# Order of loads, stores and splits around an output projection

**Trace summary.** The page is one execution under the profiler, slowest core; times in us unless marked ns, Lnnn a source line. Parts: engine busy times, 40 slices in busy tenths (PEclk is TensorE's granted clock), DMA queues, the critical chain, the costliest instruction groups (busy, mean ns, idle before and its releaser), DMA issues.

```text
span 2041.1 us, 29104 instructions
## 1 busy us (share of the span) xinstructions
PE 1961.6 (96%) x10376; PEld 1597.5 (78%) x10376; DVE 1352.0 (66%) x1879; ACT 974.5 (48%) x1278; POOL 161.7 (8%) x92
## 2 busy tenths in 40 slices
PE   8999999999987998989999999999899999999997
PEld 6878888788866776778888887888678888888885
DVE  3234676676657875687777778566887777776446
ACT  4235665665655751544444455322644444455222
POOL 0001111111203221000000002000000000002000
PEclk9999999999998998999999999999999999999999
DMA  6459469669667449311111111744511111114222
GB/s 198 144 184 254 143 175 235 198 168 242 189 181 196 150 145 283 134 62 59 44 62 49 54 62 43 258 140 146 187 62 57 46 62 46 56 41 153 73 74 94
DMA packets 211151, 262.61 MB, mean 129 GB/s; under 512 B 107792, under 2 KB 165264, under 8 KB 207120
## 3 DMA queue, kind: packets, MB, share of 16 engines
q1 hardware_dynamic: 211088, 261.77, 42.1%
HBM read 198.82 MB, written 62.91 MB: 128 GB/s over the span
## 4 chain that ended last, share of the span: by engine, by line
PE 84%; DVE 6%; DMA 3%; SPq 3%; issue 3%; ACT 2%; POOL 0%; DVEq 0%; ACTq 0%; POOLq 0%
PE bank L2062 40%; PE tile_ps L841 23%; PE bank L2103 16%; PE bank L1144 3%; SPq L385 1%; DMA x_tok<-in_x 1%; PE pv_ps L864 1%; PE scores_ps L853 1%; DMA x<-o_scratch 1%; DVE v_diag L719 1%; SPq L412 1%; SPq L402 1%; DMA w_raw<-in_w_qkv 0%; DVE x_lo L704 0%; DMA x1t_scratch<-x_tok 0%
## 5 line engine op out<-in xcount | busy, mean ns | idle before, releaser
L841 PE MATMUL tile_ps<-x_hi,w_hi 128*128 128x512 f32 x768 | 303.0, 395 | 9.6 <-DVE x_lo L704 9.4
L841 PE MATMUL tile_ps<-x_lo,w_hi 128*128 128x512 f32 x768 | 300.1, 391 | 0.0
L841 PE MATMUL tile_ps<-x_hi,w_lo 128*128 128x512 f32 x768 | 299.9, 390 | 0.0
L709 DVE TENSOR_TENSOR w_lo<-w_raw,w_hi 128x1024 fp32r<-128x1024 f32 x96 | 123.7, 1289 | 235.6 <-ACT w_hi L568 234.4
L2103 PE MATMUL bank<-inner,down_hi 128*128 128x512 f32 x704 | 226.8, 394 | 1.3 <-DVE down_lo L1660 1.3
L2103 PE MATMUL bank<-inner,down_lo 128*128 128x512 f32 x672 | 215.4, 392 | 0.0
L2062 PE MATMUL bank<-s_hi,t_hi 128*128 128x512 f32 x504 | 199.7, 396 | 7.3 <-issue 3.8
L2062 PE MATMUL bank<-s_hi,t_lo 128*128 128x512 f32 x504 | 198.2, 393 | 0.0
L2062 PE MATMUL bank<-s_lo,t_hi 128*128 128x512 f32 x504 | 196.7, 390 | 0.0
L841 PEld LDWEIGHTS tile_ps<-x_hi,w_hi 128*128 128x128 f32 x768 | 144.8, 189 | 44.6 <-DVE w_lo L709 7.7
L841 PEld LDWEIGHTS tile_ps<-x_hi,w_lo 128*128 128x128 f32 x768 | 144.9, 189 | 30.5
(11 more groups left out here) (175 smaller groups left out, 3731.7 us busy)
## 6 DMA issues: line engine op xcount, KB each, us to landing
w_raw<-in_w_qkv SPq DMA_DIRECT2D x96, 512.0 KB, 4.0
pair_raw<-in_w_gu SPq DMA_DIRECT2D x84, 512.0 KB, 4.2
qkv_scratch<-stage SPq DMA_DIRECT2D x96, 256.0 KB, 3.2
down_raw<-in_w_d SPq DMA_DIRECT2D x32, 704.0 KB, 4.1
q_in<-qkv_scratch SPq DMA_DIRECT2D x32, 256.0 KB, 6.1
k_in<-qkv_scratch SPq DMA_DIRECT2D x32, 256.0 KB, 9.0
v_in<-qkv_scratch SPq DMA_DIRECT2D x32, 256.0 KB, 11.7
o_scratch<-o_out SPq DMA_DIRECT2D x16, 512.0 KB, 8.5
```

The costliest lines, as they stand in the source:

```text
L709: nc.vector.tensor_tensor(w_lo[s][:], w_raw[s][:], w_hi[s][:].bitcast(F32), ALU.subtract).then_inc(w_ready[s], 1)
L841: last = nc.tensor.matmul(tile_ps[s][:], w[s][:, k, :], x[:, k, :], start=(k == 0 and n == 0), stop=(k == KT - 1 and n == 2))
```

**Timings so far.**

| | before |
|---|---|
| time, median of 3 | 2046.41 us |
| lowest to highest | 2042.82 to 2046.48 us |
| the profiled execution | 2042.9 us |
| its span | 2041.1 us |
| TensorE busy | 1961.6 us (96%) |
| VectorE busy | 1352.0 us (66%) |
| ScalarE busy | 974.5 us (48%) |
| mean granted clock of TensorE | 0.985 |

**Task.**

```python
def attn(x):                                   # H = 32 heads, D = 32
    q, k, v = ((x @ W.T + b).reshape(B, S, H, D) for W, b in ((Wq, bq), (Wk, bk), (Wv, bv)))
    s = einsum('bshd,bsgd->bshg', q, k) * inv_sqrt_d
    s = where(s > 0.001, s, -inf)
    out = einsum('bshg,bsgd->bshd', softmax(s), v).reshape(B, S, Hd)
    return out @ Wo.T + bo
x = layernorm(x + attn(x))
x = layernorm(x + ffn(x))                      # gate, up, silu, trunc to int8, down, trunc to int8
```

**Change tried.** The first 128 token rows are asked for before the last v tile is stored, the next 128 ahead of both halves of q, k and v. The store of the third chunk's o goes behind the load of the o tile for step 4. In the last step the split of tile 10 goes ahead of other work on ScalarE and VectorE, and the last batch's o is turned and copied ahead of the normalisation. The loads of the o tiles 12 and 13 go ahead of the store of the last x1t and of the first x blocks.

```diff
--- before.py
+++ after.py
@@ -370,9 +370,9 @@
             sp.wait_ge(w_ready[s], 1)
             sp.dma_start(w_raw[s][:], w_qkv[s * KT + 1]).then_inc(w_in[s], 16)
 
-        def iteration(chunk, it, load_tile):
-
-            for s in range(SLOTS):
+        def iteration(chunk, it, load_tile, slots=range(SLOTS)):
+
+            for s in slots:
                 row = at(sp, (it - ITERS * chunk) * P + s * HID)
                 tile = qkv_dram[chunk, :, bass.ds(row, P), :].rearrange("b p t -> p b t")
                 weights = None if load_tile is None else at(sp, load_tile + s * KT)
@@ -453,33 +453,44 @@
             load_wo(k)
         sp.wait_ge(w_ready[2], QKV_ITERS)
         load_o(2, 0, o_raw[0])
-        iteration(CHUNKS - 1, QKV_ITERS - 1, None)
-
+
+        def load_first_x(u):
+            sp.dma_start(x_tok[u][:], x[u * P:(u + 1) * P, :]).then_inc(x_tok_in[u], 16)
+
+        iteration(CHUNKS - 1, QKV_ITERS - 1, None, (0, 1))
+        sp.wait_ge(tile_done[1], QKV_ITERS)
+        load_first_x(0)
+        iteration(CHUNKS - 1, QKV_ITERS - 1, None, (2,))
         for s in range(SLOTS):
             sp.wait_ge(tile_done[s], QKV_ITERS)
         for k in range(2, 6):
             load_wo(k)
+        load_first_x(1)
         load_half(CHUNKS - 1, 0)
-        for u in range(2):
-            sp.dma_start(x_tok[u][:], x[u * P:(u + 1) * P, :]).then_inc(x_tok_in[u], 16)
         load_half(CHUNKS - 1, 1)
 
-        def finish_tile(t, u, more):
+        def store_rows(t, u):
             row = at(sp, t * P)
+            normed_at = at(sp, (t + 1) * NORM_STEPS)
+            sp.wait_ge(norm_step, normed_at)
+            sp.dma_start(x1_dram[bass.ds(row, P), :], y_tok[u][:]).then_inc(x1_stored[u], 16)
+
+        def store_turned(t, u):
+            tile_no = at(sp, t + 0)
+            sp.wait_ge(x1t_copied, t + 1)
+            sp.dma_start(x1t_dram[tile_no], x1t[u]).then_inc(x1t_stored[u], 16)
+
+        def finish_tile(t, u, more, behind_o=None):
             next_row = at(sp, t * P + 2 * P)
-            tile_no = at(sp, t + 0)
-            normed_at = at(sp, (t + 1) * NORM_STEPS)
             stored_at = at(sp, (t // 2) * 16 + 16) if isinstance(t, int) else at(sp, (t + 2 - u) * 8)
             if more and not (isinstance(t, int) and t == 0):
 
                 sp.wait_ge(o_ready, t + 1)
                 load_o(t + 2, u, o_raw[u])
-
-            sp.wait_ge(norm_step, normed_at)
-            sp.dma_start(x1_dram[bass.ds(row, P), :], y_tok[u][:]).then_inc(x1_stored[u], 16)
-
-            sp.wait_ge(x1t_copied, t + 1)
-            sp.dma_start(x1t_dram[tile_no], x1t[u]).then_inc(x1t_stored[u], 16)
+            if behind_o:
+                behind_o()
+            store_rows(t, u)
+            store_turned(t, u)
             if more:
 
                 sp.wait_ge(x1t_stored[u], stored_at)
@@ -490,9 +501,9 @@
                 finish_tile(i * 2 + u, u, True)
         finish_tile(0, 0, True)
         finish_tile(1, 1, True)
-
-        store_o(CHUNKS - 2)
-        loop(sp, 1, EARLY // 2 - 2, pair)
+        finish_tile(2, 0, True, lambda: store_o(CHUNKS - 2))
+        finish_tile(3, 1, True)
+        loop(sp, 2, EARLY // 2 - 3, pair)
 
         sp.wait_ge(q_packed, ATT_BATCHES)
         sp.wait_ge(o_stored, 64 * (CHUNKS - 1))
@@ -502,7 +513,12 @@
         sp.wait_ge(x1t_stored[0], 16 * EARLY // 2)
         start["load_x"](sp, 0)
         store_o(CHUNKS - 1, hand["last_o_stored"])
-        finish_tile(EARLY - 1, 1, False)
+        store_rows(EARLY - 1, 1)
+        sp.wait_ge(hand["last_o_stored"], 16)
+        start["load_next_o"](sp, 0, 0)
+        store_turned(EARLY - 1, 1)
+        sp.wait_ge(o_stored, 64 * CHUNKS - 16)
+        start["load_next_o"](sp, 0, 1)
         sp.wait_ge(x1t_stored[1], 16 * EARLY // 2)
         start["load_x"](sp, 1)
 
@@ -686,14 +702,15 @@
                 split_o(t + 1, 1 - u)
             if not isinstance(t, int) or t > 0:
                 take_x1t(t - 1, 1 - u)
+            if last:
+                start["split_hi"](act, 0)
             copy_o(b - 1)
             if last:
-                start["split_hi"](act, 0)
+                copy_o(b)
 
             act.wait_ge(norm_step, t * NORM_STEPS + 5)
             nc.scalar.activation(root[:], moments[:, 1:2], ACT.Sqrt, bias=eps[:]).then_inc(root_ready, 1)
         tail(act, step)
-        copy_o(ATT_BATCHES - 1)
         take_x1t(EARLY - 1, 1)
         start["split_hi"](act, 1)
 
@@ -821,15 +838,17 @@
             split_wo(n)
 
         def step(t, u, last):
-            softmax(t + TAIL, split_last_wo if isinstance(t, int) and t == 0 else None)
+            if last:
+                softmax(t + TAIL, lambda: start["split_lo"](dve, 0))
+            else:
+                softmax(t + TAIL, split_last_wo if isinstance(t, int) and t == 0 else None)
             turn_o(t + TAIL - 1)
             if last:
-                start["split_lo"](dve, 0)
+                turn_o(t + TAIL)
             else:
                 split_o(t + 1, 1 - u)
             norm(t, u)
         tail(dve, step)
-        turn_o(ATT_BATCHES - 1)
 
     def tensor(pe):
         def tile(s, new_x, chunk):
@@ -1237,11 +1256,7 @@
 
         sp.wait_ge(hand["o_copied"], ATT_BATCHES)
         load_x_op(0, "a11")
-        sp.wait_ge(hand["last_o_stored"], 16)
-        load_next_o(sp, 0, 0)
         load_half_x("a21", made["s3"], sums_in[0])
-        sp.wait_ge(hand["o_stored"], 64 * CHUNKS - 16)
-        load_next_o(sp, 0, 1)
         load_half_x("a22", made["s1"], sums_in[1])
         load_x_op(0, "a12")
         for u in range(2):
```

**Effect.** The kernel now needs 1.1% less time.

| | before | after |
|---|---|---|
| time, median | 2045.83 us (4 runs) | 2021.88 us (4 runs) |
| lowest to highest | 2042.82 to 2046.48 us | 2019.73 to 2025.18 us |
| the profiled execution, its span | 2042.9 us, 2041.1 us | 2019.73 us, 2017.9 us |
| TensorE busy | 1961.6 us (96%) | 1955.0 us (97%) |
| VectorE busy | 1352.0 us (66%) | 1357.1 us (67%) |

The ratio is 0.9894, 95% interval 0.9881 to 0.9908: 21.7 us faster (18.8 to 24.3). The spans differ by 23.2 us. TensorE does the same 10376 matrix instructions; its busy time falls by 6.6 us and VectorE's rises by 5.1, so what went is mostly TensorE's waiting.

A forecast was written before the change was run, and what follows sets the result against it. Between 585 and 790 us VectorE sets the pace, waiting beyond its own work mostly for data late in the one DMA queue. Terms of 5, 5 and 8 us sum to 18 us: 2028.5 us, 8 times in 10 between 2020 and 2038.

The forecast's parts named there:

- The token rows arrive in time, but only 5 us of the 11.7 us stay: Before the first sum of projection and token rows: VectorE's 11.7 us wait goes, but 5 us are expected as gain.
- The load for step 3, forecast 4 to 6 us earlier: Attention steps: the o tile for step 3, asked for at 634.87 us, moves forward only 4 to 6 us.
- The store of o moved behind the load of the next tile gives 5 us: At step 4: of VectorE's 6.8 us wait for the o tile's split, 5 us gained; next loads stand behind the store.
- the strongest way to a slower time: Attention blocks, x blocks and store of o become late, ScalarE's copy of o waits: 2052 us; chance of slower 0.03.
- The two terms of the attention steps: Attention steps: 5 us for the token rows asked for earlier, and 5 us for the o tile of step 4.
- Tile 12 comes 13 us earlier and closes TensorE's gap of 8.8 us: End of the stage: last o store about 5 us earlier, tile 12's load some 13 us earlier, closing TensorE's 8.8 us gap.
- 8 us for the gap, and nothing for the clock: Before transposing tile 10: 8 us counted for TensorE's 8.8 us gap, nothing for the clock.
- The splits placed earlier only trade places on VectorE: End of the stage: splits placed earlier only trade places on VectorE, counted as nothing.
- Afterwards TensorE is nearly always busy, so the gain reaches the end: After the stretch: TensorE is nearly always busy, so the sum of 18 us reaches the end.

**Why the prediction was right, and where it was too small.**

The forecast was 2028.5 us, 18 us faster; it measured 2021.88 us, 21.7 us faster by the ratio (18.8 to 24.3). The waits that it named are those that went, and each term of the sum was off: 5 us for the token rows (7.4 in the traces), 5 for the store of o (3.5), 8 for the end of the stage (10.9).

The main cause of the gain is that loads which an engine was about to wait for no longer stand behind stores and other loads in the one DMA queue; at the end of the stage it counts as well that the last batch's o is copied earlier, so that its store starts 4.9 us earlier. The gain came in two about equal parts, which together make 20.4 of the 21.7 us. With the earlier token rows and the later store of o alone, the kernel took 2032.48 us (ratio 0.9952, 9.8 us less); with the changes to the last step and the loads of tiles 12 and 13 alone, 2030.91 us (0.9948, 10.6 us less).

- *The token rows arrive in time, but only 5 us of the 11.7 us stay.* The mechanism held, the size was too small. VectorE's wait of 11.7 us went, and the first sum came 13.0 us earlier. Then GpSimd waited 10.7 us for the blocks of q, k and v and ScalarE 3.5 us for the tile of step 3, and the lead fell to 8.5 us at step 2. The load for step 3, forecast 4 to 6 us earlier, was asked for at 627.25 in place of 634.87 us, 7.6 us earlier, of which 1.3 come from ahead of the change. With the token rows alone the attention steps became 7.4 us shorter, and the kernel took 2034.34 against 2042.88 us (ratio 0.9951, 10.0 us less).
- *The store of o moved behind the load of the next tile gives 5 us.* The wait of 6.8 us for the split of that tile went, but less was left of it. Alone it gave 3.7 us (2040.25 us, ratio 0.9982), with an interval of 1.0 to 6.3 that still holds the 5; on top of the token rows it made the attention steps 3.2 us shorter. The prediction saw that later loads would stand behind the store; what took part of the gain was the other thing that the strongest way to a slower time named, ScalarE's copy into the buffer that the store still reads: it waited 5.6 us in the kernel after and 8.0 us in an execution with this move alone, with VectorE waiting 3.1 and 6.2 us for the root behind it. The two terms of the attention steps made 10 us in the forecast, and 10.9 in the trace (7.4 and 3.5), so that their errors nearly cancelled: that this sum came out is luck.
- *Tile 12 comes 13 us earlier and closes TensorE's gap of 8.8 us.* It was asked for 14.3 us earlier on the scale of the old kernel, of which 4.9 us came from the earlier store of o (forecast: 5), and the gap is gone. The splits and copies of the last step alone took 5.3 us off the stretch from step 9 to the feed-forward and left a gap of 5.24 us; the loads alone took off 7.6 us and left 2.00 us. Only with both is it closed.
- *8 us for the gap, and nothing for the clock.* This is the step that failed, the largest part of what was missing: the slow stretch behind the gap was put at nothing without a reason. The end of the stage gave 10.9 us in place of 8. Behind the gap TensorE had run at a granted clock of 0.83, part of the time at 1.2 GHz: tile 10's transposes took 1.94 us in place of 1.03, and from them to the next ones it took 14.4 us in place of 11.9, so 2.5 us on top of the 8.8. The Trainium skill says the same in "TensorE: Matmul & The Clock Gate" (Part 1): the throttled clock of 1.2 GHz is the state after idling, and activity releases it; the trace agrees, with 0.83 behind the gap and 1.00 without it. With 0.6 us won ahead of the gap and 1.0 lost to a new wait before the transposes of tile 12, whose normalisation took 2.13 us in place of 0.81 during an addition of GpSimd's, the gap and the slow stretch make the 10.9.
- *The splits placed earlier only trade places on VectorE.* Right for the step: from step 8 to step 9 it took 16.07 us before, and as much with the last step's splits and copies alone. What that part brings is the earlier store of o, which the forecast had counted; no run has the splits without the copies.
- *Afterwards TensorE is nearly always busy, so the gain reaches the end.* Right: the feed-forward's first product came 23.1 us earlier, and the end of the span 23.2 us.

The strongest way to a slower time (2052 us), blocks and stores becoming the late ones, was real in part: the waits of 10.7 and 5.6 us are those. They cost less than what was gained ahead of them. The Trainium skill's page "DMA: Bandwidth & Descriptors" (Queues, rings and completion order) has it that each DMA engine consumes the descriptors of a ring in the order in which they stand. The trace fits that, though it can't tell order from shared bandwidth: the load for step 4, asked for at 653.24 us behind a store of 2 MB, landed 9.7 us later, and the load for step 3 at 634.87 took 5.6 us.

**What to carry to other kernels.**

In one queue for loads and stores, ask first for what an engine will stand waiting for, and let stores follow; but look for the reader or writer that waits for the store to free its buffer, and where it stands in its engine's program. Follow the lead step by step at one instruction per step: a wait that is taken away is worth what is left of it when the next obstacle has passed, here 7 of 12 us. When a gap of TensorE is closed, count the slow stretch behind it too, from its own rows in the trace: here 2.5 us on top of 8.8.

**What was not expected of the hardware.**

- A slow stretch came behind a gap of only 2.00 us too: with the loads of tiles 12 and 13 alone the transposes behind it took 1.66 us in place of 1.03. From them to the next ones 13.7 us passed, where it was 14.4 behind the gap of 8.83 us, 13.9 behind one of 5.24 us (the last step's splits and copies alone) and 11.9 without a gap. The granted clock of the 16 us behind them was 0.83, 0.86 and 0.89 from the longest gap to the shortest, and 1.00 without one. So 1.8 of the 2.5 us stayed in this execution when the gap had shrunk by three quarters.
- Instructions of VectorE were held while GpSimd added the bias to the token rows. In the traces of all eight kernels, each multiplication that makes the probabilities (`probs`) and each normalisation (`y_tok`) of the ten steps that took longer than its usual 0.69 or 0.81 us had started during such an addition, and ended 0.54 to 0.56 us after it. This cost VectorE 1.6 us in the kernel before, 1.3 in the kernel after, and 3.7 in the execution with the store of o moved alone. It met the normalisation of tile 12 (2.11 to 2.14 us) in the three kernels that have the loads of tiles 12 and 13 ahead; in the kernel after, TensorE lost 1.0 us by it. So the time at which token rows land matters to VectorE in this way as well. No run moves these additions alone.
- One execution differs from the next by more than the changes that were to be told apart: 27 runs of the kernel before took 2039.97 to 2049.90 us. The profile of the store moved alone was such an outlier, 2048.14 us against a median of 2040.25; the held instructions of VectorE took 2.1 us more in it than in the profile of the kernel before; what made the rest was not found.
